# Reordering the last attention block, the rails batches and the late transposes of a fused attention and feed-forward kernel

**Profile.** The page is one execution under the profiler, slowest core; times in us unless marked ns, Lnnn a source line. Parts: engine busy times, 40 slices in busy tenths (PEclk is TensorE's granted clock), DMA queues, the critical chain, the costliest instruction groups (busy, mean ns, idle before and its releaser), DMA issues.

```text
span 1523.6 us, 26621 instructions; the slowest of 8 cores (1517.6 to 1523.6 us)
## 1 busy us (share of the span) xinstructions
PE 1427.2 (94%) x9717; PEld 748.5 (49%) x9864; DVE 757.1 (50%) x1171; ACT 686.2 (45%) x1061; POOL 63.2 (4%) x103
## 2 busy tenths in 40 slices
PE   4899979999999769999999999999999999999997
PEld 4577656666666434444444444444444444444443
DVE  5566546778777756633333333333333333333576
ACT  3677777777777635522222222222222222222446
POOL 2000000000001002100000000000000000000000
PEclk9999999999999989999999999999999999999999
DMA  9921102322222745515213123033033033032344
GB/s 172 184 70 57 57 29 77 106 98 75 76 96 83 124 148 176 197 22 90 30 27 56 18 39 56 2 54 56 0 56 56 1 56 54 3 56 39 94 145 166
DMA packets 46574, 114.23 MB, mean 75 GB/s; under 512 B 4177, under 2 KB 8401, under 8 KB 46417
## 3 DMA queue, kind: packets, MB, share of 16 engines
q0 software_dynamic: 31440, 69.51, 23.5%
q1 hardware_dynamic: 15010, 43.02, 8.3%
HBM read 129.59 MB, written 26.21 MB: 102 GB/s over the span
## 4 chain that ended last, share of the span: by engine, by line
PE 72%; ACT 7%; issue 6%; DVE 5%; DMA 4%; DVEq 4%; ACTq 2%; another core or an unknown queue 0%; POOL 0%; SPq 0%; POOLq 0%
PE psB L935 53%; PE psP L392 7%; PE psP L434 3%; PE psP L573 3%; PE psZ L909 2%; DMA wc<-wcT 2%; DVEq L971 1%; PE psPt L364 1%; DVEq L1088 1%; DMA xl<-x_carry 1%; DMA xt<-x_own 1%; ACT eK L1534 1%; ACT sK L1535 1%; DVE pk L1024 1%; ACTq L1516 1%
## 5 line engine op out<-in xcount | busy, mean ns | idle before, releaser
L935 PE MATMUL psB<-wc,h 128*128 128x512 bf16 x4003 | 900.0, 379 | 9.5 <-issue 2.8
L935 PEld LDWEIGHTS psB<-wc,h 128*128 128x128 bf16 x4096 | 389.6, 98 | 483.4 <-issue 33.3
L1431 DVE TENSOR_TENSOR oacc<-oacc,psB 128x1024 f32<-128x1024 f32 x236 | 288.1, 1221 | 517.7 <-PE psB L935 517.7
L1610 ACT ACTIVATE h<-psZ 128x1024 bf16<-128x1024 f32 x127 | 129.9, 1023 | 617.7 <-PE psZ L909 617.6
L392 PE MATMUL psP<-xT,wk_bf 128*128 128x256 bf16 x1024 | 126.9, 276 | 4.1 <-DMA wk_bf<-wqkvT 3.1
L434 PE MATMUL psP<-wv_bf,xT 128*128 128x512 bf16 x489 | 124.9, 379 | 4.7 <-ACT va L1552 1.9
L1612 ACT ACTIVATE h<-psZ 128x1024 bf16<-128x1024 f32 x127 | 129.3, 1018 | 0.0
L392 PEld LDWEIGHTS psP<-xT,wk_bf 128*128 128x128 bf16 x1024 | 99.3, 99 | 20.5 <-issue 5.4
L573 PE MATMUL psP<-wout_bf,ctxT 128*128 128x512 bf16 x233 | 62.5, 389 | 14.7 <-DVE ctxT L1004 5.9
L1475 ACT ACTIVATE zK<-psP,bqkv_sb 128x256 bf16<-128x256 f32 x128 | 52.9, 470 | 36.4 <-PE psP L392 36.3
L392 PE MATMUL psP<-xT,wq_bf 128*128 128x256 bf16 x512 | 63.6, 272 | 6.0 <-DVE ctx L1091 2.6
(11 more groups left out here) (159 smaller groups left out, 1112.0 us busy)
## 6 DMA issues: line engine op xcount, KB each, us to landing
wc<-wcT POOLq DMA_DIRECT2D x32, 1024.0 KB, 14.2
xl<-x_carry SPq DMA_DIRECT2D x16, 512.0 KB, 6.2
xl<-x_own SPq DMA_DIRECT2D x16, 512.0 KB, 4.4
ao_dr<-ao SPq DMA_DIRECT2D x32, 256.0 KB, 2.0
ai<-ao_dr POOLq DMA_DIRECT2D x16, 512.0 KB, 5.7
xt<-x_own POOLq DMA_DIRECT2D x16, 512.0 KB, 5.2
x_dr<-xt POOLq DMA_DIRECT2D x16, 512.0 KB, 3.3
y_out<-oacc SPq DMA_DIRECT2D x15, 512.0 KB, 3.6
```

Of the source, the lines that this page charges most:

```text
L935: m = t.matmul(psB[:, c:c + 512], hb[st % 3][:, cc * 512 + tt * 128:cc * 512 + tt * 128 + 128], wcb[grp % 2][:, cc * 1024 + oh * 512:cc * ...
L1431: v.tensor_tensor(acc, acc, part, op=ALU.add).then_inc(S["v_oa"], 1)
L1610: a.activation(hb[st % 3][:, b * 2048:b * 2048 + 1024], ps[:, 0:1024], AF.Gelu).then_inc(S["a_g1"], 1)
```

**Timings so far.**

| | before |
|---|---|
| time, median of 3 runs (lowest to highest) | 1527.21 us (1526.29 to 1527.31) |
| the profiled execution's own time | 1525.16 us |
| its span, slowest core (all cores) | 1523.6 us (1517.6 to 1523.6) |
| TensorE matmul busy | 1427.2 us (94%) |
| VectorE / ScalarE busy | 757.1 us (50%) / 686.2 us (45%) |
| `c_proj` matmuls (L935, 4096 in 256 tiles) busy, idle before them | 900.0 us, 9.5 us |
| output projection matmuls (L573) busy, idle before them | 62.5 us, 14.7 us |
| share of L935 in the chain that ended last | 53% |

**Task.**

```python
# layer: attention with positive features, then a rail feed-forward, each between layer norms
x = x + layernorm(attn(layernorm(x)))
x = x + layernorm(ffn(layernorm(x)))
# attn, per head: q, k, v = x @ w_qkv.T; qf, kf = features(q), features(k)
kv_cum = cumsum(kf * v) + kv_state         # causal, chunk by chunk
k_cum = cumsum(kf) + k_state
out = (qf @ kv_cum) / max(qf . k_cum, 1e-6)
out = out @ w_out.T + b_out
# ffn: 64 rails of width 16, 4 heads, up 4 times, GELU, then one wide projection
y = einsum('btri,hrij->bthrj', xr, rail_maker)
z = einsum('bthrj,hrkj->bthrk', y, rail_up_proj)
out = gelu(z) @ w_cproj.T                  # 16384 -> 1024
```

**Patch.** In the block before the last, the transposes of normalised tile 4 (`tl`) leave for the last block, and `tc` (the transposes of the second half of the context) comes from the last block into it. VectorE's copy of these moves ahead of the last query features; two statistics move behind the first mask. ScalarE copies the state at another place in each of the two blocks. In the feed-forward, the rails batch moves from the end of even steps to the middle of odd ones, and the late transposes from the end of odd steps to the end of even ones; they then wait for both halves of a GELU (`a_ge`) and no longer for the first (`a_g1`).

```diff
--- before.py
+++ after.py
@@ -44,7 +44,7 @@
     "p_tk", "v_tk", "p_q", "a_zq", "a_sqq", "p_nq", "v_nq", "a_rnq", "p_bq", "v_znq", "p_mq",
     "a_fq", "v_fq", "p_v", "a_v", "p_S", "a_S", "p_ks", "v_ks", "p_x", "v_A", "p_c", "v_ctx",
     "p_tc", "v_tc", "p_o", "a_o", "v_sh", "v_s2", "a_r2", "v_x1", "v_s3", "a_r3", "v_lt",
-    "p_tl", "a_tl", "p_rb", "v_rb", "p_ra", "a_g1", "a_ge", "p_cp", "v_oa", "v_sf", "v_sm", "a_rf", "v_nmf",
+    "p_tl", "a_tl", "p_rb", "v_rb", "p_ra", "a_ge", "p_cp", "v_oa", "v_sf", "v_sm", "a_rf", "v_nmf",
     "a_ap", "v_fin",
 )
 
@@ -70,12 +70,12 @@
         return ([("K", b, 0), ("TK", a, 0), ("K", b, 1), ("TC", z, 1), ("TK", a, 1), ("K", b, 2),
                  ("O", z, 2), ("K", b, 3), ("O", z, 3)] + [("Q", b, i) for i in range(4)]
                 + [("C", a, 0), ("C", a, 1), ("V", b, 0), ("C", a, 2), ("V", b, 1), ("V", b, 2),
-                   ("TC", a, 0), ("V", b, 3), ("TL", 0, b - NC - 3), ("C", a, 3), ("C", a, 4),
-                   ("O", a, 0), ("C", a, 5), ("TK", b, 0), ("O", a, 1), ("TK", b, 1)])
+                   ("TC", a, 0), ("V", b, 3), ("C", a, 3), ("C", a, 4), ("O", a, 0), ("C", a, 5),
+                   ("TK", b, 0), ("O", a, 1), ("TK", b, 1), ("TC", a, 1)])
     if b == NB:
 
-        return [("TC", z, 1), ("O", z, 2), ("O", z, 3), ("C", a, 0), ("C", a, 1), ("TL", 0, NA - 1),
-                ("C", a, 2), ("TC", a, 0), ("C", a, 3), ("O", a, 0), ("C", a, 4), ("C", a, 5),
+        return [("O", z, 2), ("TL", 0, NA - 2), ("O", z, 3), ("C", a, 0), ("C", a, 1),
+                ("TL", 0, NA - 1), ("C", a, 2), ("TC", a, 0), ("C", a, 3), ("O", a, 0), ("C", a, 4), ("C", a, 5),
                 ("O", a, 1), ("TC", a, 1), ("O", a, 2), ("O", a, 3)]
     if b < NC:
         return ([("K", b, i) for i in range(4)] + [("V", b, j) for j in range(3)]
@@ -841,7 +841,6 @@
             proj_v(b, 3, 0)
             om_q(b, 1)
             proj_v(b, 3, 1)
-            tl(b - NC - 3)
             context(a, 1, 0)
             spread_q(b, 2)
             context(a, 1, 1)
@@ -850,19 +849,20 @@
             context(a, 1, 2)
             outp(a, 0, 1)
             om_q(b, 2)
+            tk(b, 0)
             state(a, 1)
             key_sums(a, 1, (1,))
-            tk(b, 0)
             outp(a, 1, 0)
             om_q(b, 3)
             tk(b, 1)
+            tc(a, 1)
             outp(a, 1, 1)
 
 
             a, z = NB - 1, NB - 2
             scores(a, 0, 0)
-            tc(z, 1)
             outp(z, 2, 0)
+            tl(NA - 2)
             outp(z, 2, 1)
             scores(a, 0, 1)
             outp(z, 3, 0)
@@ -915,8 +915,7 @@
                 n["ra"] += 1
 
             def late_tl(k):
-
-                t.wait_ge(S["a_g1"], n["ra"])
+                t.wait_ge(S["a_ge"], n["ra"])
                 t.wait_ge(S["v_lt"], k + 1)
                 turn(0, lnt[k % 2]).then_inc(S["p_tl"], 1)
                 n["tl"] = k + 1
@@ -954,14 +953,17 @@
             c_proj(0, (1,))
             rails_batch(2)
             c_proj(1, (1,))
-            late_tl(NA)
             for T in range(2, NSTR * 4):
-                c_proj(T)
-                if T % 2 == 0 and T // 2 + 2 < 2 * NSTR:
-                    rails_batch(T // 2 + 2)
-
-                if T % 2 and T < 2 * (NT - NA):
-                    late_tl(NA + T // 2)
+                if T % 2 == 0:
+                    c_proj(T)
+
+                    if T // 2 - 1 < NT - NA:
+                        late_tl(NA + T // 2 - 1)
+                else:
+                    c_proj(T, (0,))
+                    if T // 2 + 2 < 2 * NSTR:
+                        rails_batch(T // 2 + 2)
+                    c_proj(T, (1,))
 
 
         def vector_program(v):
@@ -1337,20 +1339,20 @@
             tk(b, 0)
             key_sums(a, 1, ks + 2)
             o_stats(a, 0)
+            feat_q(b, 2)
             tk(b, 1)
-            feat_q(b, 2)
-            out_stats(5)
+            tc(a, 1)
             feat_q(b, 3)
-            o_stats(a, 1)
 
 
             a, z = NB - 1, NB - 2
             mask(a, 0, 0)
-            tc(z, 1)
+            o_stats(z, 1)
+            out_stats(5)
             mask(a, 0, 1)
-            out_norm(5)
             context(a, 0, 0)
             o_stats(z, 2)
+            out_norm(5)
             mask(a, 1, 0)
             context(a, 0, 1)
             context(a, 0, 2)
@@ -1608,7 +1610,7 @@
                     a.wait_ge(S["dao1"], 16 * NT)
                 ps = psZ if k else psB
                 a.activation(hb[st % 3][:, b * 2048:b * 2048 + 1024], ps[:, 0:1024],
-                             AF.Gelu).then_inc(S["a_g1"], 1)
+                             AF.Gelu)
                 a.activation(hb[st % 3][:, b * 2048 + 1024:(b + 1) * 2048], ps[:, 1024:2048],
                              AF.Gelu).then_inc(S["a_ge"], 1)
 
@@ -1765,22 +1767,22 @@
             feat_q(b, 0)
             evict_v(b, 3)
             feat_q(b, 1)
-            tl(b - NC - 3)
             evict_o(q, 0)
-            state(2 * q + 2)
             feat_q(b, 2)
             evict_o(q, 1)
+            state(2 * q + 2)
             feat_q(b, 3)
-            rstd3(5)
-            rstd2(2 * (q - NC))
 
 
             q, z = NB - 1, NB - 2
             evict_o(z, 2)
+            tl(NA - 2)
+            rstd2(2 * (z - NC))
+            rstd3(5)
             evict_o(z, 3)
+            state(2 * q + 1)
+            tl(NA - 1)
             rstd2(2 * (z - NC) + 1)
-            tl(NA - 1)
-            state(2 * q + 1)
             evict_o(q, 0)
             evict_o(q, 1)
             rstd2(2 * (q - NC))
@@ -1817,10 +1819,10 @@
                              scale=rsf[:, 4 + r:5 + r]).then_inc(S["a_ap"], 1)
 
             for T in range(NSTR * 4):
-                if T % 2 == 0 and T // 2 + 2 < 2 * NSTR:
+                if T % 2 and T // 2 + 2 < 2 * NSTR:
                     gelu(T // 2 + 2)
-                if T % 2 and T < 2 * (NT - NA):
-                    tl(NA + T // 2)
+                if T % 2 == 0 and 0 <= T // 2 - 1 < NT - NA:
+                    tl(NA + T // 2 - 1)
                 if T % 4 == 3 and NA + 2 + T // 2 < NT:
                     rstd3_two(NA + 2 + 2 * (T // 4))
                 grp, tb = STR[T // 4]
```

**Effect.** Run time stayed within half a per cent, down by 0.48%.

| | before | after |
|---|---|---|
| time, median of 6 runs | 1527.64 us | 1520.11 us |
| ratio, 95% interval | | 0.9952 (0.9934 to 0.9969) |
| span of the profiled execution, slowest core | 1523.6 us | 1517.7 us |
| mean span of its 8 cores | 1521.0 us | 1514.9 us |
| `c_proj` matmuls: idle before them | 9.5 us | 3.5 us (now L934) |

The account below looks back on a forecast made before the run. TensorE has the work but waits in the last attention block on the in-order queues of VectorE and ScalarE. Near 10 us gained and 0.6 us charged: 1527.2 - 10 + 0.6 = about 1518 us, range 1514 to 1523 us.

Parts of the forecast that it names:

- three waits of TensorE in the last attention block: Last attention block: of TensorE waits of 1.65, 4.89 and 5.66 us, 1.65, about 3 and about 4 should go.
- a clock that recovers: Eight projection matmuls after the longest early wait took 3.35 us against 1.8; about 1.5 us should go.
- The state copy: Last attention block: ScalarE's state copy, put ahead of the statistics, saves about 4 of TensorE's 5.66 us wait.
- The turned context: Last attention block: VectorE's copy, moved before the last query features, saves about 3 of TensorE's 4.89 us wait.
- The early transposes: Last attention block: they hold an output projection's PSUM bank; taking them out removes the whole 1.65 us wait.
- The late part: Feed-forward: little gain; the wait only moves from the transposes to the rails batch, charged at 0.6 us.
- a loop longer than TensorE's work: Late tiles: normalise, reload, add, measure; statistics start 17.44 us apart against some 14 us of matmul; left unchanged.
- The other side: New rails waits add about 2 us in four rounds, VectorE returns the block's gain: near 1531 us; slower 0.03.

**Why the prediction was right, and where its sum was off.**

The forecast was 1518 us, a gain of 9.6; the kernel reached 1520.11, a gain of 7.5, on the side and by the mechanism that was forecast. Its sum counted three waits of TensorE in the last attention block and a clock that recovers, and charged a little for the late tiles.

**The main cause.** The gain comes from the last attention block alone, where TensorE stood behind other engines' queues. With the attention half of the change alone the kernel took 1518.55 us against 1526.63 before, ratio 0.9949 (0.9931 to 0.9967). On the mean of eight cores of the whole change the stretch from the last value projection to the first feed-forward projection fell from 49.42 to 41.50 us, and TensorE's waits in it from 18.32 to 9.81.

**The state copy** was named as the largest term, about 4 us of a 5.66 us wait. That was right. ScalarE's copy of the state stood behind an activation that waited for statistics from VectorE. Moving the copy ahead cost that activation nothing: after the change the copies end at about 539.1 us, and the statistics come at 542.73. With the state copy put back alone the kernel took 1523.06 us, the stretch grew by 3.66 us and a wait of 5.27 us returned.

**The turned context** was put at about 3 us of a 4.89 us wait. With the turned context put back alone the kernel took 1521.93 us and the stretch grew by 2.92 us, though a wait of 5.13 us returned. The reasoning held: VectorE has its features and masks to do either way, so without this wait TensorE's next scores wait 2.04 us for a mask instead. With the long wait back that one is gone, and all waits of the stretch together grew by only 2.42 us (from 9.81 to 12.23).

**The early transposes**, which held a PSUM bank for 1.65 us, were to be worth all of it. The wait is gone: none over 0.21 us stands on any core ahead of that output projection now. It was 1.65 us only on the slowest core and one other, whose traces show three of the projection's four matmuls; on the other six, which show all four, it was 1.44. If the prices of the two parts above add up, they make 6.58 of the 7.92 us; the other 1.34 belong to these transposes, to the rest of the new orders, or to both. That was not run apart.

**A wait that the forecast did not name** is gone too. In the block before the last, TensorE waited 1.28 us for ScalarE's query features (1.28 or 1.29 on every core), and these stood behind the other copy of the state, which the change moves behind them. TensorE's and ScalarE's timeline before:

```profile
523.74 0.38 PE L492 MATMUL psF<-znQ,omega_bf 128*128 128x256 bf16 x2 [1.28 <-ACT sQ L1546]
```

```profile
520.93 0.58 ACT L1558 CAST S_sb<-psS 64x512 bf16<-64x512 f32 x1
521.52 0.58 ACT L1560 CAST S_sb<-psS 64x512 bf16<-64x512 f32 x1
522.13 0.78 ACT L1545 ACTIVATE eQ<-psF,svecs 128x512 bf16<-128x512 f32 x1
522.81 0.68 ACT L1546 ACTIVATE sQ<-psF,svecs 128x512 bf16<-128x512 f32 x1
```

and TensorE's after:

```profile
522.07 0.38 PE L492 MATMUL psF<-znQ,omega_bf 128*128 128x256 bf16 x2
```

So it is partly luck that the three wait terms (1.65 + 3 + 4 = 8.65) come so near the measured fall of the waits, 18.32 - 9.81 = 8.51: a fourth wait went that the sum lacks, and new ones came, the longest of 2.04 and 1.46 us.

**The term that was wrong is the clock.** The forecast took 1.5 us more, because eight projection matmuls ran 3.35 us at half clock and would do so no longer. At that place it was right: after the change two sets of four take 1.02 and 1.03 us on the slowest core. But the stretch as a whole fell by only 7.92 us, less than its waits, so no clock gain is left in it. Read in half-microsecond windows of the block stretch, the time at half clock fell from 12.4 to 8.5 us a core, while the work lost to it (TensorE's busy time times one minus the granted clock) went from 3.5 to 3.7 us. Before, TensorE was idle for 5.4 of the 12.4 us and busy for 7.0; after, it was idle for 1.1 of the 8.5 and busy for 7.4. What went was idle time at half clock, and the work at half clock stayed. On the slowest core the clock stayed at 1.00 through the first output projections and fell to 0.50 later, at about 539 us, where contexts and output projections are at work: four matmuls took 1.87 us instead of 1.02. The Trainium skill ("TensorE: Matmul & The Clock Gate", Part 1) says that the gate follows how busy the array has lately been; this trace agrees in that the clock fell in the stretch with short steps and many waits, and came back at 545 us, behind steps that followed each other without a wait.

**The late part** was to cost 0.6 us. The stretch from the first feed-forward projection to the end grew by 0.97 us (by 1.65 in the kernel with that half alone, which took 1528.62 us). The forecast said that the statistics form a loop longer than TensorE's work, so that the wait only moves. The rounds of that loop are 16.5 us long before and 16.6 after (mean of three rounds on eight cores), and four token tiles take 15.58 us of TensorE when nothing waits. So the loop is longer, but by about 1 us and not by the 3.4 that the forecast's two figures leave: its 17.44 us were one round of one core, and its 14 us left out the transposes and the rails batches. With ScalarE's part of the loop (the late reciprocal standard deviations) left out, the kernel took 1516.44 us, the waits fell from 4.62 to 1.67 us a core and the stretch from 959.35 to 956.97. VectorE's timeline after the change shows one round:

```profile
580.10 1.53 DVE L1130 TENSOR_SCALAR lnt<-xt,mv,rs 128x1024 bf16<-128x1024 f32 x2 [0.91 <-ACT rs L1586]
...
586.97 1.28 DVE L1116 SCALAR_TENSOR_TENSOR xt<-ai,rs,xt 128x1024 f32<-128x1024 f32 x1 [2.44 <-DMA xt<-x_own]
...
595.43 0.21 DVE L974 BATCH_NORM_AGGREGATE mv<-st 128x2 f32<-128x12 f32 x1
...
597.67 1.53 DVE L1130 TENSOR_SCALAR lnt<-xt,mv,rs 128x1024 bf16<-128x1024 f32 x2 [0.91 <-ACT rs L1586]
```

Normalising frees the tile's buffer, the reload lands at about 587, the measuring ends at 595.6, and the next normalising waits for ScalarE's statistics. Nothing in this circle got shorter with the rails batch elsewhere: the round stayed at 16.5 to 16.6 us. Between kernels with the new and the old order the new place costs 0.8 to 1.7 us; why it is this much and not 0.6 was not taken apart.

**The other side**, 2 us of new rails waits in each of four rounds and the block's gain given back by VectorE, didn't come about. (Its 1531 us isn't worked out: 8 us on top of 1527.2 would be 1535. Nor was VectorE full: on the slowest core before, it was busy for 32.3 of the 49.1 us of the block stretch.) After the change, on the slowest core, the rails batches wait 1.35, 1.93, 1.22 and 0.60 us, but these replace waits of the transposes, and the sum a core rose only from 3.88 to 4.62 us.

**What to carry to other kernels.**

When an engine's queue is in order, look for an instruction that waits long, and see what behind it has its input already: moving one copy ahead of a statistics step that was waiting was worth 3.7 us here. Price a wait by what would be waited for next without it, as the returned 5.13 us wait cost only 2.9. And don't book clock recovery from one place, or from the length of the time at half clock: here that time fell by 3.9 us, nearly all of it idle, and the work under it didn't shrink.

**What the hardware showed that I had not expected.**

The granted clock fell to 0.50 (1.2 GHz) in the last block on all eight cores after the change, though no wait of TensorE there was longer than 2.05 us on any core; before the change the falls stood beside waits of 4.89 and 5.66 us. The half-clock time was 6.8 to 10.2 us a core in this one execution, and the work lost 2.6 to 4.5 us, so cores that run the same program lose unequal amounts.

ScalarE's change between the function set of GELU and that of logarithm and exponential takes 1.28 us each way in the late rounds, twice a round. The Trainium skill ("ScalarE: Activation LUTs", What ACT_TABLE_LOAD costs) gives about 1283 ns for such a load; the trace agrees.
